# Rotary queries of the last four tiles turned whole, with halves exchanged by transfers

**Trace summary.** The page is one execution under the profiler, slowest core; times in us unless marked ns, Lnnn a source line. Parts: engine busy times, 40 slices in busy tenths (PEclk is TensorE's granted clock), DMA queues, the critical chain, the costliest instruction groups (busy, mean ns, idle before and its releaser), DMA issues.

```text
span 223.6 us, 4161 instructions
## 1 busy us (share of the span) xinstructions
PE 204.6 (92%) x1568; PEld 143.5 (64%) x1568; DVE 174.0 (78%) x440; ACT 110.0 (49%) x233; POOL 36.2 (16%) x83
## 2 busy tenths in 40 slices
PE   7589777987899999999999999999999999999995
PEld 2455344545586776875877877978787857445553
DVE  1788888899998188795679857998997996886542
ACT  2377986664767375254378441012421364285330
POOL 2016404320011101332021030003031130000000
PEclk9999999999999999999999999999999999999999
DMA  6999900640000000000000000000000000000022
GB/s 205 382 361 415 272 12 3 220 169 0 1 3 0 3 0 3 0 0 3 0 0 6 0 0 3 0 0 3 0 3 0 1 3 0 0 0 0 12 81 97
DMA packets 5987, 12.64 MB, mean 57 GB/s; under 512 B 880, under 2 KB 3696, under 8 KB 5456
## 3 DMA queue, kind: packets, MB, share of 16 engines
q1 hardware_dynamic: 5312, 11.77, 15.0%
q10 hardware_dynamic: 656, 0.62, 0.8%
HBM read 11.34 MB, written 1.05 MB: 55 GB/s over the span
## 4 chain that ended last, share of the span: by engine, by line
PE 64%; DVE 19%; ACT 9%; issue 4%; DMA 2%; SPq 0%; DVEq 0%
PE bank L1375 13%; PE bank L1406 10%; PE bank L1433 10%; PE bank L1349 6%; PE bank L1255 4%; PE bank L1452 4%; PE bank L1338 4%; DVE peak L809 3%; ACT above_magic L407 3%; PE bank L1396 3%; DMA arena_a<-w_attn 2%; PE bank L1301 2%; PE bank L1240 2%; DVE arena_a L874 2%; DVE peak_sum L819 2%
## 5 line engine op out<-in xcount | busy, mean ns | idle before, releaser
L407 ACT ACTIVATE above_magic<-bank,round_factor 128x256 f32<-128x256 f32 x56 | 23.6, 474 | 16.5 <-DVE round_factor L827 16.2
L1406 PE MATMUL bank<-absorbed_values,arena_u 128*128 128x256 f32 x128 | 29.9, 383 | 0.5 <-ACT arena_u L451 0.5
L1406 PEld LDWEIGHTS bank<-absorbed_values,arena_u 128*128 128x128 f32 x128 | 23.5, 190 | 3.9 <-ACT arena_u L451 1.1
L809 DVE TENSOR_REDUCE peak<-bank 128x2 f32<-128x512 f32 x28 | 19.1, 683 | 8.8 <-PE bank L1255 8.6
L1255 PE MATMUL bank<-stack_w,rows_T 128*128 128x256 f16 x144 | 21.2, 274 | 5.1 <-DVE rows_T L833 3.6
L690 POOL TENSOR_TENSOR arena_u<-arena_u,srec 128x1024 f32<-128x1024 f32 x8 | 15.2, 1901 | 59.3 <-DVE srec L906 59.3
L1433 PE MATMUL bank<-rows_T,stack_w 128*128 128x512 f16 (+1 forms) x96 | 22.0, 380 | 0.2 <-DVE xs L911 0.2
L1255 PEld LDWEIGHTS bank<-stack_w,rows_T 128*128 128x128 f16 x144 | 12.2, 97 | 13.8 <-DVE rows_T L833 7.7
L664 POOL TENSOR_TENSOR floor_product<-peak_floor,round_factor 128x2 f32<-128x2 f32 x28 | 8.3, 295 | 75.0 <-DVE round_factor L827 61.3
L1301 PE MATMUL bank<-arena_u 128*128 128x256 f32 x64 | 17.5, 389 | 0.0
L1338 PE MATMUL bank<-latent_qT,wqr 96*128 96x256 f32 x64 | 17.0, 390 | 0.6 <-ACT latent_qT L441 0.4
(11 more groups left out here) (140 smaller groups left out, 371.7 us busy)
## 6 DMA issues: line engine op xcount, KB each, us to landing
arena_a<-w_attn SPq DMA_DIRECT2D x8, 256.0 KB, 7.7
arena_o<-w_o SPq DMA_DIRECT2D x2, 1024.0 KB, 12.8
arena_k<-w SPq DMA_DIRECT2D x1, 1408.0 KB, 5.9
arena_k<-w_ukqT SPq DMA_DIRECT2D x1, 1280.0 KB, 9.2
xs<-x SPq DMA_DIRECT2D x4, 256.0 KB, 7.4
out<-xs SPq DMA_DIRECT2D x8, 128.0 KB, 1.7
arena_k<-w SPq DMA_DIRECT2D x1, 640.0 KB, 6.8
row_high<-seg SPq DMA_DIRECT2D x1, 512.0 KB, 9.3
```

The source lines that it names most:

```text
L407: last = nc.scalar.activation(above_magic[:, i, :], src, ACT.Identity, scale=round_factor[:, i:i + 1], bias=MAGIC)
L809: nc.vector.tensor_reduce(peak[:, t], src, axis=AX.X, op=ALU.max, apply_absolute_value=True).then_inc(peaked[g], 1)
L1406: last = nc.tensor.matmul(bank(7)[:, 0:D], probs_T[i % 2][:, P * m:P * (m + 1)], absorbed_values[:, i // 2, m, :], start=m == 0, stop=m == ...
```

**Timings so far.**

- time, median of 3: 225.48 us (225.26 to 227.9)
- the profiled execution's own time: 225.45 us
- span of its trace: 223.6 us
- TensorE matmul (PE) busy: 204.6 us, 92%
- TensorE weight load (PEld) busy: 143.5 us, 64%
- VectorE (DVE) busy: 174.0 us, 78%
- ScalarE (ACT) busy: 110.0 us, 49%
- GpSimd (POOL) busy: 36.2 us, 16%
- granted clock, mean of the span: 0.998
- one ternary part of the feed-forward weights on VectorE (L943, L944), from 139.54: 0.58 + 0.95 us
- the thresholds ahead of them (L916 to L920), from 136.22 to 137.02: 0.8 us
- chain that ended last, by engine: PE 64%, DVE 19%, ACT 9%, issue 4%, DMA 2%

**Computes.**

```python
def _L0_attn_ref(x, W):            # 8 layers, W 8 x 256 x 256
    def layer(h, w):
        hq = _quant_act(h)         # rows scaled to 127, rounded
        wq = _quant_weight(w)      # -1, 0, 1 times mean(|w|) + EPS
        return jnp.einsum('bsh,oh->bso', hq, wq), None
    y, _ = jax.lax.scan(layer, x, W)
    return y

def _L0_xattn_ref(q, kv, seg_id, W_kvc, W_dq, W_uq, W_qr, W_uk, W_kr, W_uv, W_o):
    H, HD, KVC, QC, R, LOOKBACK, NEG = 16, 128, 64, 96, 64, 8, -1e30
    def _rope(x, L):
        half = x.shape[-1] // 2
        inv_freq = 1.0 / 10000.0 ** (jnp.arange(half) / half)
        ang = jnp.arange(L)[:, None] * inv_freq
        cos, sin = jnp.cos(ang), jnp.sin(ang)
        x1, x2 = x[..., :half], x[..., half:]
        return jnp.concatenate([x1 * cos - x2 * sin, x1 * sin + x2 * cos], axis=-1)
    b, lq, _ = q.shape
    lk = kv.shape[1]
    kv_c, q_c = kv @ W_kvc, q @ W_dq
    q_nope = (q_c @ W_uq).reshape(b, lq, H, HD).transpose(0, 2, 1, 3)
    q_rope = (q_c @ W_qr).reshape(b, lq, H, R).transpose(0, 2, 1, 3)
    k_nope = (kv_c @ W_uk).reshape(b, lk, H, HD)
    v = (kv_c @ W_uv).reshape(b, lk, H, HD)
    q_rope, k_rope = _rope(q_rope, lq), _rope(kv_c @ W_kr, lk)
    scores = (jnp.einsum('bhqd,bkhd->bhqk', q_nope, k_nope) + jnp.einsum('bhqr,bkr->bhqk', q_rope, k_rope)) / np.sqrt(HD + R)
    good = (k_ids <= seg_id[:, :, None]) & (k_ids >= seg_id[:, :, None] - LOOKBACK)
    attn = jax.nn.softmax(jnp.where(good[:, None], scores, NEG), axis=-1)
    return jnp.einsum('bhqk,bkhd->bqhd', attn, v).reshape(b, lq, H * HD) @ W_o

def _L0_ffn_ref(x, w1, w2, w3):    # _bitlinear: weights rounded to -1, 0, 1
    hidden = jax.nn.sigmoid(_bitlinear(x, w1)) * _bitlinear(x, w2)
    return _bitlinear(hidden, w3)

x = x + _L0_attn_ref(_layernorm(x), L0_attn_W)                 # x: 4 x 256 x 256
x = x + _L0_xattn_ref(_layernorm(x), ctx_2048, itok, ...)      # ctx: 4 x 64 x 256
x = x + _L0_ffn_ref(_layernorm(x), w1, w2, w3)                 # w1, w2: 704 x 256
```

**Patch.** For tiles 4 to 7 (steps 8 to 15), `turn` multiplies by the cosines and by a third table, the sines with the second half negated. SyncE then copies the second product into another buffer with the halves of 32 partitions exchanged, four transfers of 32 partitions for each step (`swap_halves`), and `add_swapped` on VectorE adds it to the first. `rope_scores` makes one product per head there, with the first form of the keys. Around it, the sums, thresholds and first ternary parts of the feed-forward weights are made earlier, the norm of the feed-forward part (tiles 0 to 3) and its transposes later, the fifth tile's second transposes get a bank of their own, and some loads change places.

```diff
@@ -36,6 +36,7 @@
...
 HALF = L * 2
+TURNED = 8
 WAKE = 14
@@ -73,7 +74,7 @@
...
         wkr = sb("wkr", [KVC, 2, 2 * R], F32)
-        cos_sin_q = sb("cos_sin_q", [P, 2, S], F32)
+        cos_sin_q = sb("cos_sin_q", [P, 3, S], F32)
         cos_sin_k = sb("cos_sin_k", [P, 4, LK], F32)
@@ -149,6 +150,7 @@
...
         int_rows_T = rows_T[:, :, 0:KD * P]
+        swapped_queries = [a[:, i:i + 2, :] for a in (above_magic, normed) for i in (4, 6)]
         wake = stack_below[:]
@@ -175,7 +177,7 @@
...
         seg_in = sem("seg_in")
-        w_o_in = sem("w_o_in")
+        w_o_in = [sem(f"w_o_in{n}") for n in range(2)]
         ff_in = sem("ff_in")
@@ -200,6 +202,8 @@
...
         rotary_turned = sem("rotary_turned")
+        rotary_swapped = [sem(f"rotary_swapped{n}") for n in range(4)]
+        queries_turned = sem("queries_turned")
         scores_done = sem("scores_done")
@@ -293,7 +297,7 @@
...
         def probs_bank(i, part):
-            return bank({(2, 1): 2, (NT - 1, 1): 3}.get((i, part), 6))
+            return bank({(2, 1): 2, (5, 1): 2, (NT - 1, 1): 3}.get((i, part), 6))
 
@@ -312,6 +316,17 @@
...
                 sp.dma_start(stack_w_f32[:, l, :], w_attn[:, l, :]).then_inc(stack_w_in[l], 16)
+
+            def swap_halves(k):
+
+                b, n = divmod(k, 4)
+                sp.wait_ge(rotary_turned, k + 1)
+                if k >= TURNED + 4:
+                    sp.wait_ge(queries_turned, k - TURNED - 3)
+                for j in range(4):
+                    into = slice(R // 2 * j, R // 2 * (j + 1))
+                    of = slice(R // 2 * (j ^ 1), R // 2 * ((j ^ 1) + 1))
+                    sp.dma_start(swapped_queries[n][into], rotary_q[b % 2][of, 1, 2 * n:2 * n + 2, :]).then_inc(rotary_swapped[n], 16)
 
@@ -323,12 +338,12 @@
...
             load_x(2)
-            load_x(3)
+            sp.dma_start(uvT, w_uvT).then_inc(uv_in, 16)
+            for n in range(2):
+                sp.dma_start(wo[:, H // 2 * n:H // 2 * (n + 1), :], w_o[:, H // 2 * n:H // 2 * (n + 1), :]).then_inc(w_o_in[n], 16)
             load_stack(6)
             load_stack(7)
-            sp.dma_start(uvT, w_uvT).then_inc(uv_in, 16)
-            for n in range(2):
-                sp.dma_start(wo[:, H // 2 * n:H // 2 * (n + 1), :], w_o[:, H // 2 * n:H // 2 * (n + 1), :]).then_inc(w_o_in, 16)
+            load_x(3)
             sp.dma_start(wdq[:], w_dq).then_inc(queryside_in, 16)
@@ -338,6 +353,8 @@
...
             sp.dma_start(ff_w3[0:F - (FJ - 1) * P, FJ - 1, :], w3[0:F - (FJ - 1) * P, FJ - 1, :]).then_inc(ff_in, 16)
+            for k in range(TURNED, 4 * B):
+                swap_halves(k)
             for i in range(NT):
@@ -572,6 +589,8 @@
...
             round_rows(1, 8)
+            for n in range(3):
+                feed_forward_sums(n)
             copy_turned(8)
@@ -595,8 +614,6 @@
...
 
-            for n in range(3):
-                feed_forward_sums(n)
             deviations(4)
@@ -608,19 +625,19 @@
...
             exps(4)
-            deviations(5)
             copy_probs(4, 0)
...
             exps(5)
-            high_rows(range(0, 4))
+            deviations(5)
             copy_probs(5, 0)
-            copy_rows(0)
             copy_probs(5, 1)
             exps(6)
+            high_rows(range(0, 4))
             deviations(6)
             copy_probs(6, 0)
+            copy_rows(0)
+            copy_probs(6, 1)
             copy_rows(1)
-            copy_probs(6, 1)
             exps(7)
@@ -871,10 +888,19 @@
...
                 for c in range(2):
+                    angles = c if k < TURNED else 2 * c
                     last = nc.vector.tensor_tensor(rotary_q[b % 2][:, c, 2 * n:2 * n + 2, :],
                                                    rotary_bank(k).rearrange("p (m s) -> p m s", m=2),
-                                                   cos_sin_q[:, c:c + 1, :].to_broadcast([P, 2, S]), ALU.mult)
+                                                   cos_sin_q[:, angles:angles + 1, :].to_broadcast([P, 2, S]), ALU.mult)
                 last.then_inc(rotary_turned, 1)
+
+            def add_swapped(k):
+
+                b, n = divmod(k, 4)
+                dve.wait_ge(rotary_turned, k + 1)
+                dve.wait_ge(rotary_swapped[n], 64 * (b - 1))
+                q = rotary_q[b % 2][:, 0, 2 * n:2 * n + 2, :]
+                nc.vector.tensor_tensor(q, q, swapped_queries[n], ALU.add).then_inc(queries_turned, 1)
 
@@ -913,8 +939,8 @@
...
                 dve.wait_ge(ff_totals_ready, 1)
-                link(nc.vector.tensor_scalar(ff_scales[:, 0:2], bank(1)[:, 0:2], 1.0 / (F * D), 1e-8, ALU.mult, ALU.add))
-                link(nc.vector.tensor_reduce(ff_sums[:, 0:1], bank(1)[:, 2:4], axis=AX.X, op=ALU.add))
+                link(nc.vector.tensor_scalar(ff_scales[:, 0:2], bank(5)[:, 0:2], 1.0 / (F * D), 1e-8, ALU.mult, ALU.add))
+                link(nc.vector.tensor_reduce(ff_sums[:, 0:1], bank(5)[:, 2:4], axis=AX.X, op=ALU.add))
                 link(nc.vector.tensor_scalar(ff_scales[:, 2:3], ff_sums[:, 0:1], 1.0 / (F * D), 1e-8, ALU.mult, ALU.add))
@@ -1098,6 +1124,8 @@
...
             factors(1, 12)
+            feed_forward_thresholds()
+            ternary(0)
             peaks(1, 13)
@@ -1120,40 +1148,46 @@
...
             add_attn(2)
+            ternary(1)
             turn(8)
...
             turn(10)
-            feed_forward_thresholds()
+            add_swapped(8)
             turn(11)
-            ternary(0)
-            ternary(1)
+            add_swapped(9)
+            add_swapped(10)
             ternary(2)
+            add_swapped(11)
+            turn(12)
+            add_attn(3)
 
...
             less_max(4)
-            turn(12)
-            add_attn(3)
             turn(13)
+            turn(14)
             sums(4)
-            dve.wait_ge(attn_added, 4)
+            add_swapped(12)
+
+            both_maxima(5)
+            less_max(5)
+            turn(15)
+            add_swapped(13)
+            add_swapped(14)
+            sums(5)
+            add_swapped(15)
+            add_attn(4)
+            dve.wait_ge(attn_added, 5)
             statistics(range(0, 4))
...
 
+            both_maxima(6)
+            less_max(6)
             norm_scales(5, ROW_SCALE)
             normalized(5, ff_normed)
-            both_maxima(5)
-            less_max(5)
-            turn(14)
-            turn(15)
-            sums(5)
-            add_attn(4)
-            low_rows(range(0, 4))
-
-            ternary(3)
-            both_maxima(6)
-            less_max(6)
             sums(6)
             add_attn(5)
+            low_rows(range(0, 4))
+            ternary(3)
 
@@ -1287,7 +1321,9 @@
...
                             pe.wait_ge(uv_in, 16)
-                            pe.wait_ge(w_o_in, 32)
+                            pe.wait_ge(w_o_in[0], 16)
+                        elif j == 2:
+                            pe.wait_ge(w_o_in[1], 16)
                     for e in range(2):
@@ -1333,6 +1369,8 @@
...
                     pe.wait_ge(rotary_turned, k if 4 <= k < 9 else k - 1)
+                if k == 8:
+                    pe.wait_ge(ff_thresholds_ready, 1)
                 for e in range(2):
@@ -1366,14 +1404,18 @@
...
                 if part == 0:
-                    pe.wait_ge(rotary_turned, 4 * b + 4)
+                    if 4 * b < TURNED:
+                        pe.wait_ge(rotary_turned, 4 * b + 4)
+                    else:
+                        pe.wait_ge(queries_turned, 4 * b + 4 - TURNED)
                     if i == 0:
                         pe.wait_ge(krot_ready, 2)
+                blocks = 2 if 4 * b < TURNED else 1
                 for r in range(4 * part, 4 * part + 4):
-                    for n in range(2):
+                    for n in range(blocks):
                         for m in range(2):
                             last = nc.tensor.matmul(bank(3 + m)[:, LK * r:LK * (r + 1)], rotary_q[b % 2][half(m), n, r, pos],
-                                                    key_turns[half(m), b, n, :], start=False, stop=n == 1 and r == H // 2 - 1)
+                                                    key_turns[half(m), b, n, :], start=False, stop=n == blocks - 1 and r == H // 2 - 1)
                 if part == 1:
@@ -1390,7 +1432,7 @@
...
                     pe.wait_ge(probsT_copied, 2 * i)
-                elif part == 1 and i not in (2, NT - 1):
+                elif part == 1 and i not in (2, 5, NT - 1):
                     pe.wait_ge(probsT_copied, 2 * i + 1)
@@ -1563,6 +1605,9 @@
...
             mask_scores(2)
+            pe.wait_ge(ff_sums_ready, 3)
+            pe.wait_ge(rotary_turned, 8)
+            nc.tensor.matmul(bank(5)[:, 0:4], ones[:], ff_sums[:], start=True, stop=True).then_inc(ff_totals_ready, 1)
             turn_stack(1, 11)
@@ -1596,18 +1641,18 @@
...
             turn_probs(3, 1)
-            pe.wait_ge(ff_sums_ready, 3)
```

(42 more changed lines are left out.)

**Estimate beforehand.** VectorE was taken to set the end: 1.5 us more work + 2.3 and 1.5 of waits - 3.4 of idle time used up = 1.9 us slower, 227.4 us; range 223.5 to 230.8 us.

**Outcome.** Run time went up by 4.4%.

The kernel after took 236.32 us (median of 5, 235.5 to 237.81) beside 227.17 us for the kernel before (median of 5, 225.26 to 227.9): a ratio of 1.0445, 95% interval 1.0397 to 1.0493. It is slower by more than the forecast's range allowed.

What follows compares the result with a forecast made beforehand.

Steps and rivals of the forecast that it cites:

- Which engine sets the end: From the fifth tile's scores to the last one's, VectorE, with net 1.5 us more work, becomes the engine setting the end.
- TensorE's saving of 7.3 us: Half of the 3.68 us rotary products goes in each of four tiles, all on the path; it turns into waiting.
- The transfers: Each addition comes 3.5 us after its turn; before tile 4's scores and tile 6's, 2.3 us of that stays uncovered.
- The idle time given back: VectorE's idle time from the fifth tile's scores to the last one's, 1.37 + 2.06 = 3.4 us, is used up.
- Work beside GpSimd's normalising: VectorE's work there may stretch, as two small subtractions did to 2.40 us before: 1.5 us.

**Why the prediction was wrong.**

The forecast was 227.4 us, 0.9% slower, from 223.5 to 230.8 us; the kernel took 236.3 us.

**Which engine sets the end: right in part.** I held that TensorE's saving of 7.3 us would turn into waiting, because VectorE was nearly full (20.63 of 22.00 us busy) and got eight additions more. The saving did not reach the end: with the transfers left out, the kernel with half of the rotary products and the additions took 230.15 us, and the kernel with all products, no transfers, no additions and the same order took 230.33, so the halved products and the additions together were worth 0.2 us. With the transfers left out and the norm back in its old place, VectorE was what I forecast: busy for 22.50 of the 24 us up to tile 6's maxima, which started 1.8 us later than before the change. In the kernel as it was changed it was not. There VectorE was busy for 14.38 of the 22 us from 138 to 160 and waited for transfers and for TensorE. With only the transfers left out it still waited 1.30 us for TensorE at tile 6's maxima: TensorE had stood 2.66 us for tile 4's probabilities, and behind that wait it ran at its lower clock (granted 0.50 from 154 to 158 us).

**The transfers: mechanism right, size wrong by far.** I counted 3.5 us from a turn to its addition, four issues of 0.46 us and a landing of 1.7 us, and 2.3 us of it uncovered. Without the transfers the kernel took 6.2 us less (236.32 and 230.15 us; 5.0 by the traces), and with them VectorE waited 7.4 us in all for landings. The step that failed treated each turn's transfers as if the queue were free. Sixteen transfers of steps 8 to 11 stand in one queue, 0.59 us each with 0.04 between them and one of 1.54 us, from 136.69 to 147.70; the last step was turned by 142.56 us, its issues began only at 145.21, and its addition started at 149.26, 6.7 us after the turn. TensorE stood still for 4.24 us. A landing of 2.0 us was near the 1.7 us of the forecast. With half of the transfers on a second queue the time was 233.46 us, 2.9 us better; there ScalarE's first four issues took 4.04 us, so how much of the cost is issuing and how much landing stays open. The Trainium skill, page "Trainium Kernel Development and Optimization", Key Constraints, says that transfers issued from several engines run on the same 16 engines and save the sequencer's issue time alone; the trace agrees, in that no median landing got shorter (2.0 us on one queue, 2.0 to 3.4 us on two).

**The idle time given back: wrong.** I took off 3.4 us because VectorE had that much idle time in the stretch and would work through it. Most of that idle time did not stand where the moved work went: between tile 6's and tile 7's maxima the kernel before had a wait of 1.12 us. The new order takes the norm of tiles 0 to 3, all but its statistics, from ahead of tile 6's maxima, where VectorE then waited 3.08 us for TensorE, and puts it, with the low halves and a ternary part, between tile 6's and tile 7's maxima, where VectorE then has no gap and all that follows waits. With only the new order, and all rotary products, this stretch was 15.35 us long in place of 10.45, the third product pair of the feed-forward part started 4.9 us later by the traces (195.16 and 190.27), and the kernel was 1.4% slower than the one before (interval 0.95% to 1.85%). My sum counted VectorE's work as a total and had no term for its place.

**The main cause, then.** The exchange of halves by transfers, all on one queue, costs 6.2 us of the 9.2 us by which the kernel got slower (236.32 us with it, 230.15 us without, 227.17 us before the change; by the traces 5.0 of 9.9). The rest, 3.0 us by the medians and 4.9 by the traces, is VectorE's work and order: it lies between the last two maxima. The two parts do not simply add up with every order: with the norm put back in its old place the kernel took 235.62 us with the transfers, within the spread of after, because the later turn of step 15, the last of the rotary steps, made TensorE wait 4.24 us for it; with no transfers it took 227.48 us, still 0.6% above the kernel before. So no placing of the norm that was tried makes the halved products pay.

**Work beside GpSimd's normalising: right in size, little of it on the path.** I gave it 1.5 us. The second ternary part, moved next to it, had an instruction of 2.17 us that takes 0.58 elsewhere, 1.6 us more; the first turn behind it came 0.8 us later than before, and the first transfer waits for that turn. Without transfers none of it was left at tile 6's maxima, which start at 166.88 us with the new order alone and at 166.89 before the change. So of the 1.5 us at most 0.8 counted. The Trainium skill, page "SBUF — State Buffer", Who interferes with whom, states that VectorE in its two-port modes and GpSimd block each other for a whole instruction, and that VectorE with two operands in SBUF, the on-chip memory, contends with a GpSimd instruction that reads it. The trace agrees with both beside GpSimd's 1.90 us: the instruction of 2.17 us has one such operand (that it runs in such a mode is not shown), and the two subtractions to low halves that took 2.40 us there in the kernel before, and 0.75 elsewhere, have two.

**TensorE's clock: not foreseen, and a small part at most.** Behind its wait of 4.24 us TensorE ran at the lower of its two levels for some 9 us (granted 0.52 from 150 to 159 us), and half of tile 4's rotary products took 3.68 us in place of 1.9. With filling matmuls in this wait and the one ahead of tile 6's products both ran at the full clock, and tile 6's and tile 7's maxima came 0.8 us sooner. The kernel took 236.04 us, 0.3 us less: the clock fell behind a later wait of 3.40 us, and from tile 7's maxima to the third product pair it took 14.08 us in place of 12.94. VectorE and the transfers set the rest.

What stays open: the kernel before had executions from 225.4 to 228.3 us, and only one near 225.5 has a trace, so the order's cost is 4.9 us by traces and 3.0 us by the medians (230.33 and 227.34). The transfers alone in the whole of the old order were not run, nor filling matmuls without the transfers.

**What to carry to other kernels.**

When work moves from a full engine to one that is nearly full, a sum of busy time and idle time is not enough: ask for each moved piece which wait stands there, and whether the engine had its idle time before or behind that place. When an exchange through transfers is put between two engines, count the queue as an engine of its own, with all transfers of neighbouring steps in line, and look at the last one's landing. Half the products on TensorE were worth 0.2 us here without the transfers, as the scores' way through maxima, sums and normalising took as long as before.

**What the runs showed of the hardware.**

- One transfer of 32 partitions with 2 KB each, from on-chip memory to on-chip memory, held SyncE's queue for 0.51 to 0.59 us, single ones for 1.41 and 1.54 us; each store of 128 KB at the end of the kernel before held it for 0.33 to 0.44 us.
- TensorE's clock fell to the lower level behind waits of quite different length: 4.24 us after the change (granted 0.52 from 150 to 159 us), 2.66 us with the transfers left out (0.50 from 154 to 158), and, after the change, 1.25 us ahead of tile 6's products (0.54 from 172 to 176). Waits of 1.61 and 1.41 us with the new order alone left it at 1.00 (178 to 186 and 186 to 192 us).
